# An embedding-interaction kernel: two fields moved from selection by matmul to indirect gather, with a new order of gathers and gram chunks

### What is the reference?

```python
e = jnp.stack([tbl_0[ids[:, 0]], ..., tbl_31[ids[:, 31]]], axis=1)   # 2048 x 32 x 64
gram = jnp.einsum('bnd,bmd->bnm', e, e)
z = gram[:, rows, cols]                # rows, cols = triu_indices(32, k=1): 496 products
h = jnp.concatenate([z, dense_ctx], axis=1)           # 512 wide
h = jnp.maximum(h @ W_top1 + b_top1, 0.0)             # 512
h = jnp.maximum(h @ W_top2 + b_top2, 0.0)             # 256
y = h @ W_top3                                        # 1
```

### What was edited?

Fields 16 and 21, both with tables of 1250 rows, are gathered instead of selected. So eighteen fields are selected (seven pairs of 8 chunks, two pairs of 10, 152 chunks in place of 172) and fourteen are gathered, in four groups in place of three; there are 56 gathers a unit. No gather waits for a selection or a landing any more, and three spacers follow each one. The ids, spread over the partitions, lie in five slots of one pair each in place of one place for every field. In unit 0 they are loaded in two variants, as they are and less half of the field's chunks, and one VectorE instruction there compares both variants with one column of row numbers and so makes two chunks. On TensorE parts of the selection of the next unit and halves of layer 2 stand between gram chunks; in unit 0 all turns of the second round come before the last gram chunk of the first.

```diff
-SELECTED = [7, 8, 9, 11, 12, 15, 17, 18, 20, 22, 24, 25, 27, 28, 16, 21, 23, 29, 30, 31]
+SELECTED = [7, 8, 9, 11, 12, 15, 17, 18, 20, 22, 24, 25, 27, 28, 23, 29, 30, 31]
...
-ALONE = [[], [*range(0, 5), *range(12, 16), *range(46, 48)], [*range(0, 5), *range(11, 15), *range(44, 48)],
-         [*range(0, 3), *range(9, 14)]]
-GATES = [{}, {5: 0, 16: 2}, {5: 0, 15: 2}, {3: 0, 14: 2}]
...
+def in_halves(chunks):
+    step = chunks // 2
+    whole = [[], []]
+    for c in range(step // 2):
+        whole[0].append((2 * c, c, 0, 2))
+    if step % 2:
+        whole[0].append((step - 1, step // 2, 0, 1))
+        whole[1].append((0, step // 2, 1, 1))
+    for c in range(step - step // 2, step):
+        whole[1].append((2 * (c - step + step // 2) + step % 2, c, 0, 2))
+    return whole
+def places(chunks, half):
+    return [c + chunks // 2 * v for _, c, variant, count in half for v in range(variant, variant + count)]
...
-            def load_wide(u, w):
-                if u > 0:
-                    sp.wait_ge(onehot_ready, piece_no(u - 1, w, 1, 1) + 1)
-                sp.dma_start(ids_wide[:, WIDE * w:WIDE * w + WIDE, :],
-                             ids_scratch[u, WIDE * w:WIDE * w + WIDE, :].partition_broadcast(P))\
-                  .then_inc(wide_in[w], 16)
+            def load_wide(u, g):
+                n = wide_no(u, g)
+                if n >= WIDE_SLOTS:
+                    sp.wait_ge(onehot_ready, 4 * (n - WIDE_SLOTS + 1))
+                variants = 2 if u == 0 else 1
+                sp.dma_start(ids_wide[:, n % WIDE_SLOTS, :, 0:variants, :],
+                             ids_scratch[2 * g:2 * g + 2, u, 0:variants, :].partition_broadcast(P))\
+                  .then_inc(wide_in[n % WIDE_SLOTS], 16)
...
+                for g in range(WIDE_SLOTS + 3):
+                    load_wide(u + 1, g)
                 sp.wait_ge(gram_emptied, 2 * emptied_no(u + 1, 0, 0))
                 for s in range(Q):
                     rows_out(u, s, slice(0, P), slice(P * s, P * s + P))
                 rows_back(u)
+                for g in range(WIDE_SLOTS + 3, N_PAIRS):
+                    load_wide(u + 1, g)
                 if u > 0:
                     store(u - 1)
             for r in range(ROUNDS):
...
-            def landed(u, r, x, k, h):
-                so_far = 2 * len(GROUPS[x]) * u + 2 * (k - GROUPS[x].start) + h + 1
-                pool.wait_ge(rows_in[r][x], 16 * so_far)
             for u in range(UNITS):
                 if u < 2:
                     pool.wait_ge(gat_ids_in[u], 16)
                 of_unit = [(r, x, k, h) for r in range(ROUNDS) for x in range(N_TURNS) for k in GROUPS[x] for h in range(2)]
-                for n, (r, x, k, h) in enumerate(of_unit):
+                for r, x, k, h in of_unit:
                     if u > 0 and k == GROUPS[x].start and h == 0:
                         pool.wait_ge(gat_full, gat_no(u - 1, r, x) + 1)
-                    if n in GATES[u]:
-                        pool.wait_ge(onehot_used, piece_no(u, GATES[u][n], 0, 1) + 1)
                     gather(u, r, x, k, h)
-                    if n in ALONE[u]:
-                        landed(u, r, x, k, h)
-                    else:
-                        for _ in range(SPACERS):
-                            spacer()
+                    for _ in range(SPACERS):
+                        spacer()
...
+            dve.wait_ge(half_chunks_ready, len(set(chunks)))
+            nc.vector.tensor_scalar(sel_f16[:, 1, :], sel_ids[:], half_chunks[:, 0:1], None, ALU.subtract)\
+              .then_inc(sel_f16_ready, 1)
...
             def one_hots(u, g, half):
+                w = wide_no(u, g)
                 if half == 0:
-                    dve.wait_ge(wide_in[g], 16 * (u + 1))
+                    dve.wait_ge(wide_in[w % WIDE_SLOTS], 16 * (w // WIDE_SLOTS + 1))
                 for at in range(2):
                     k, n = 2 * g + at, piece_no(u, g, half, at)
                     if n >= RING:
                         dve.wait_ge(onehot_used, n - RING + 1)
-                    c0, c1 = halves[k][half]
-                    for c in range(c0, c1):
-                        last = nc.vector.tensor_scalar(onehot[:, n % RING, c - c0, :], ids_wide[:, k, :],
-                                                       row_ids[chunks[k]][:, c:c + 1], None, ALU.is_equal)
+                    if u > 0:
+                        for place, c in enumerate(places(chunks[k], halves[k][half])):
+                            last = nc.vector.tensor_scalar(
+                                onehot[:, n % RING, place, :], ids_wide[:, w % WIDE_SLOTS, at, 0, :],
+                                row_ids[chunks[k]][:, c:c + 1], None, ALU.is_equal)
+                    for place, c, variant, count in halves[k][half] if u == 0 else []:
+                        last = nc.vector.tensor_scalar(
+                            onehot[:, n % RING, place:place + count, :],
+                            ids_wide[:, w % WIDE_SLOTS, at, variant:variant + count, :],
+                            row_ids[chunks[k]][:, c:c + 1], None, ALU.is_equal)
                     last.then_inc(onehot_ready, 1)
...
-                    select(1, 0)
+                    select(1, 0, (0,))
                     gram(0, 0, 0)
+                    select(1, 0, (1,))
                     gram(0, 0, 1)
                     turn(0, 1, 0)
                     turn(0, 1, 1)
                     gram(0, 0, 2)
+                    for x in range(2, N_TURNS):
+                        turn(0, 1, x)
                     gram(0, 0, 3)
-                    turn(0, 1, 2)
                     select(1, 1, (0,))
                     gram(0, 1, 0)
-                    gram(0, 1, 1)
                     select(1, 1, (1,))
-                    gram(0, 1, 2)
-                    gram(0, 1, 3)
+                    for c in range(1, CHUNKS):
+                        gram(0, 1, c)
...
-                    turn(u, 1, 2)
-                    select(u + 1, 1)
+                    for x in range(2, N_TURNS):
+                        turn(u, 1, x)
+                    select(u + 1, 1, (0,))
                     gram(u, 1, 0)
+                    select(u + 1, 1, (1,))
                     gram(u, 1, 1)
                     layer2(u - 1, 0)
                     gram(u, 1, 2)
+                    layer2(u - 1, 1, range(0, J1 // 2))
                     gram(u, 1, 3)
-                    layer2(u - 1, 1)
+                    layer2(u - 1, 1, range(J1 // 2, J1))
```

More of the change, by code:

```diff
@@ L28 @@
 RING = 4
-WIDE = 2
+WIDE_SLOTS = 5
 STAGE_SLOTS = 4
@@ L65, in piece_no, with wide_no @@
     return 4 * (N_PAIRS * u + g) + 2 * half + at
+def wide_no(u, g):
+    return N_PAIRS * u + g
+def in_halves(chunks):
[11 more added lines that the diff above has]
+    return [c + chunks // 2 * v for _, c, variant, count in half for v in range(variant, variant + count)]
 def pair_row(n, m):
@@ L74, in dlrm_tower_kernel @@
     first_chunk = [sum(chunks[:k]) for k in range(N_SEL)]
-    halves = [((0, c // 2), (c // 2, c)) for c in chunks]
-    half_most = max(b - a for h in halves for a, b in h)
+    halves = [in_halves(c) for c in chunks]
+    half_most = max(chunks) // 2
     pair_chunks = [(first_chunk[2 * g], chunks[2 * g] + chunks[2 * g + 1]) for g in range(N_PAIRS)]
@@ L93, in dlrm_tower_kernel @@
         gat_ids = sb("gat_ids", [P, UNITS * ROUNDS * 2 * N_GAT], I32)
-        sel_ids = sb("sel_ids", [P, N_SEL * BATCH // P], I32)
-        sel_f16 = sb("sel_f16", [P, N_SEL * BATCH // P], F16)
-        ids_wide = sb("ids_wide", [P, N_SEL, UNIT], F16)
+        sel_ids = sb("sel_ids", [N_SEL * UNITS, UNIT], I32)
+        sel_f16 = sb("sel_f16", [N_SEL * UNITS, 2, UNIT], F16)
+        half_chunks = sb("half_chunks", [N_SEL * UNITS, 1], F32)
+        ids_wide = sb("ids_wide", [P, WIDE_SLOTS, 2, 2, UNIT], F16)
         tabs = sb("tabs", [P, sum(chunks), PARTS, DIM], BF16)
@@ L120, in dlrm_tower_kernel @@
         tower_ps = psum("tower_ps", [P, 2, UNIT], F32)
-        ids_scratch = nc.dram_tensor("ids_scratch", (UNITS, N_SEL, UNIT), F16, kind="Internal").ap()
+        ids_scratch = nc.dram_tensor("ids_scratch", (N_SEL, UNITS, 2, UNIT), F16, kind="Internal").ap()
         products = [nc.dram_tensor(f"products{u}", ((FIELDS + 1) * G_PITCH, UNIT), F32, kind="Internal").ap()
@@ L129, in dlrm_tower_kernel @@
         scratch_out = sem("scratch_out")
-        wide_in = [sem(f"wide_in{w}") for w in range(N_SEL // WIDE)]
+        half_chunks_ready = sem("half_chunks_ready")
+        wide_in = [sem(f"wide_in{t}") for t in range(WIDE_SLOTS)]
         stage_in = [sem(f"stage_in{t}") for t in range(STAGE_SLOTS)]
@@ L213, in _ @@
             sp.dma_start(gat_ids[:, 0:first], ids_gat[:, 0:first]).then_inc(gat_ids_in[0], 16)
-            sp.wait_ge(sel_f16_ready, 1)
-            sp.dma_start(ids_scratch.rearrange("u k x -> (u k x)").rearrange("(p x) -> p x", p=P), sel_f16[:])\
+            sp.wait_ge(sel_f16_ready, 2)
```

(44 more changed lines are left out.)

### Where does the old version spend its time?

The page is one execution under the profiler, slowest core; times in us unless marked ns, Lnnn a source line. Parts: engine busy times, 40 slices in busy tenths (PEclk is TensorE's granted clock), DMA queues, the critical chain, the costliest instruction groups (busy, mean ns, idle before and its releaser), DMA issues.

```text
span 465.0 us, 15005 instructions
## 1 busy us (share of the span) xinstructions
PE 403.5 (87%) x6516; PEld 227.8 (49%) x6516; DVE 231.2 (50%) x717; ACT 166.7 (36%) x264; POOL 271.1 (58%) x680
## 2 busy tenths in 40 slices
PE   0787788967779999889799999998799999698998
PEld 0343344554445554455445555554445555355476
DVE  2999999722138886007147888016037884000000
ACT  3356746411044435220153534220154444131222
POOL 7888888737418888426427888327318898400000
PEclk9999999987779999999989999999789999799999
DMA  5944822101056821000067722001057211014620
GB/s 182 369 127 136 286 55 51 42 14 21 19 97 139 231 65 42 16 16 16 16 103 152 213 63 48 18 13 21 14 101 161 48 21 21 16 21 73 123 56 0
DMA packets 38235, 37.50 MB, mean 81 GB/s; under 512 B 13781, under 2 KB 26903, under 8 KB 38042
## 3 DMA queue, kind: packets, MB, share of 16 engines
q1 hardware_dynamic: 31594, 29.04, 24.9%
q0 software_dynamic: 6144, 6.30, 6.8%
q10 hardware_dynamic: 432, 1.21, 0.7%
HBM read 28.45 MB, written 8.09 MB: 79 GB/s over the span
## 4 chain that ended last, share of the span: by engine, by line
PE 74%; DVE 14%; issue 7%; DMA 2%; ACT 2%; DVEq 0%; ACTq 0%
PE sel_ps L501 39%; PE tower_ps L546 12%; PE gram_ps L530 12%; DVE onehot L452 10%; PE tower_ps L556 7%; PE gat_ps L515 2%; DVE tabs L440 2%; DVE work L435 2%; PE tower_ps L564 2%; ACT vecs L316 1%; DMA ids_wide<-ids_scratch 1%; DMA ids_scratch<-sel_f 1%; DMA sel_ids<-in_ids_sel_dram 1%; ACT work L333 0%; ACT tabs L309 0%
## 5 line engine op out<-in xcount | busy, mean ns | idle before, releaser
L501 PE MATMUL sel_ps<-onehot,tabs 128*64 128x512 bf16 x2064 | 237.4, 387 | 31.4 <-DVE onehot L452 16.5
L452 DVE TENSOR_SCALAR onehot<-ids_wide,row_ids 128x512 bf16<-128x512 f16 x688 | 202.5, 365 | 124.5 <-PE sel_ps L501 115.2
L275 POOL DMA_INDIRECT rows<-in_tbl_dram,gat_ids x192 | 195.4, 1018 | 111.9 <-DMA rows<-in_tbl_dram,gat_ids 54.2
L501 PEld LDWEIGHTS sel_ps<-onehot,tabs 128*64 128x64 bf16 x2064 | 125.4, 112 | 139.3 <-issue 42.9
L316 ACT COPY vecs<-sel_ps 64x256 f32<-64x256 f32 x160 | 97.0, 606 | 111.4 <-PE sel_ps L501 68.1
L271 POOL MEMSET spare<- 128x1 f32 x480 | 75.4, 157 | 18.5
L530 PE MATMUL gram_ps<-vecs 64*32 64x32 f32 x4096 | 55.0, 206 | 27.4 <-issue 25.8
L530 PEld LDWEIGHTS gram_ps<-vecs 64*32 64x32 f32 x4096 | 45.1, 109 | 51.1 <-issue 47.9
L546 PE MATMUL tower_ps<-work,w_sb 128*128 128x512 f32 (+1 forms) x160 | 61.1, 527 | 0.0
L459 DVE COPY work<-gram_ps 128x512 f32<-128x512 f32 x8 | 5.2, 688 | 69.1 <-PE gram_ps L530 69.1
L546 PEld LDWEIGHTS tower_ps<-work,w_sb 128*128 128x128 f32 x160 | 29.4, 193 | 19.2 <-issue 17.2
(11 more groups left out here) (13 smaller groups left out, 25.3 us busy)
## 6 DMA issues: line engine op xcount, KB each, us to landing
ids_wide<-ids_scratch SPq DMA_DIRECT2D x40, 256.0 KB
rows<-in_tbl_dram,gat_ids POOLq DMA_INDIRECT x192
products<-work SPq DMA_DIRECT2D x12, 248.0 KB
products<-work SPq DMA_DIRECT2D x24, 120.0 KB
work<-in_packed_dram SPq DMA_DIRECT2D x5, 512.0 KB
work<-products SPq DMA_DIRECT2D x9, 256.0 KB
work<-in_packed_dram SPq DMA_DIRECT2D x3, 640.0 KB
work<-in_packed_dram ACTq DMA_DIRECT2D x2, 512.0 KB
```

Of the source, the lines that this page charges most:

```text
L275: nc.gpsimd.indirect_dma_start(out=rows[:, r, k, h, :], out_offset=None, in_=tables[GATHERED[k]], in_offset=bass.IndirectOffsetOnAxis(ap=g ...
L452: last = nc.vector.tensor_scalar(onehot[:, n % RING, c - c0, :], ids_wide[:, k, :], row_ids[chunks[k]][:, c:c + 1], None, ALU.is_equal)
L501: last[at] = nc.tensor.matmul(sel_ps[DIM * at:DIM * at + DIM, n % 2, :], tabs[:, first_chunk[k] + c, part, :], onehot[:, piece_no(u, g, ha ...
```

### How fast was the old version?

| what | before |
|---|---|
| median of 3 runs | 467.88 us (465.5 to 471.8) |
| the profiled execution, its own time | 467.05 us |
| its span in the trace | 465.0 us |
| mean granted TensorE clock, share of full | 0.956 |
| TensorE (PE) busy | 403.5 us (87%) |
| GpSimd (POOL) busy | 271.1 us (58%) |
| VectorE (DVE) busy | 231.2 us (50%) |
| ScalarE (ACT) busy | 166.7 us (36%) |
| TensorE, share of the chain that ended last | 74% |

### Did it help?

Slower: a run takes 16.9% more time than it did.

The changed kernel takes 547.24 us (median of 10 runs, 544.56 to 550.64) against 468.69 us before (10 runs): a ratio of 1.169, 95% interval 1.164 to 1.174. The profiled execution has a span of 541.1 us, against 465.0.

The account below looks back on a forecast made before the run. TensorE, busy for 87% of the span, was taken to set the time almost everywhere. Gains of 5 us in unit 0, about 6.2 in each other unit and a microsecond or so from fillers took 467.9 to 443 us, range 431 to 457.

Parts of the forecast that it names:

- The step that failed: Gram stretches of units 1 to 3: with fillers between chunks, gram stays unchanged or gets 1 us better per unit.
- all gathers fit under TensorE's time: GpSimd, all units: gathers with three spacers come to some 335 us, at unit 0's pace 401, under TensorE's time.
- The rival: Gathers beside nearly every gram chunk starve it, some 3 us per chunk, or hold turns: about 475 us; slower, chance 0.06.
- Unit 0: First unit: about 5 us gained, not more, as TensorE, ready near 90 us, waits for gathers ending near 100.
- The terms for selection and turns: Units 1 to 3: a ten-chunk pair less saves 6.60 us, added turns cost some 2 us in all; about 6.2 us each.

### Why was the prediction wrong?

The forecast was 443 us, 25 us faster, and the kernel became 79 us slower.

**The main cause.** Gathers that run beside the gram's small matmuls starve TensorE, and the change let them run through most of it. Emptying the two lists that make gathers wait for a selection or their landing in the kernel before, with nothing else changed, took it from 468.2 to 550.5 us, as far as the whole change (547.2). In the changed kernel, leaving the gathers of units 1 to 3 out gave 424.9 us. A chunk of 128 gram matmuls takes 1.22 us alone and, in unit 1, 8.3 us beside gathers.

**The step that failed** was "With fillers in units 1 to 3 I expect gram unchanged or 1 us better per unit". A filler is other work of TensorE's, put between two gram chunks. The step was read from one place of the trace before, where 122 gram matmuls ran through behind a filler. But the gathers beside it waited for their landing and came 2.7 us apart, and in the same trace other chunks behind fillers broke: the four of unit 1's first round took 2.2 to 3.2 us each (186.28 to 189.43 us the first), and the first of unit 3 6.1 us, beside the last gathers. With a gather every 1.52 us, about the first 45 matmuls behind a filler run, and then bursts of some 4 to 20 with gaps of 0.4 to 0.5 us; fillers don't shield the gram, and chunks behind them are whole only where gathers don't run (1.22 us a chunk in the run without them). Units 1 and 2 became 23.1 and 20.9 us longer, not 6 us shorter. That all gathers fit under TensorE's time, as was also said, held (the last one starts at 426.7 of 541.1 us), but it was not what counted.

**The rival was named, and priced too low.** The prediction gave the starved gram 3 us in most of the 32 chunks and 475 us in all; 3 us in 17 chunks are already 51 us, which put on its 443 make 494. Two things were left out besides. A broken chunk costs 7 us more than a whole one, and 5 to 6 more than the chunks of unit 1 before, not 3. And where TensorE ran in such bursts its granted clock fell: to 0.50, the lower of its two levels, from 100 to 120 us, with TensorE busy for 10.9 of these 20 us. So the fillers ran slow as well: eight tower matmuls took 6.43 us in place of 3.63. The trace before already held the warning: in unit 0's gram, where gathers with spacers and without waits ran beside it, two chunks took 10 us (110.2 to 120.2) and the clock was granted at 0.78.

**Unit 0** was to give 5 us. Selection there ended sooner, as the first gram matmul began at 82.1 us in place of 93.0. The last gather of the unit started at 105.32 us, against the forecast of about 100, but TensorE did not stand waiting for it from near 90: held up in the gram, it came to the last turn at 110 us and waited 0.7 us. From its first gram matmul on the unit took 93.5 us to the next unit's third pair of selected fields, before 38.2 us, with gathers beside nearly every chunk of it. So unit 0 lost 44.5 us, the largest part of the whole.

**The terms for selection and turns were right in kind.** A pair of ten chunks still costs 6.6 us and is gone; eight transposes still take 1.02 us. Where no gathers run, from unit 3's third pair to the end, the kernel is 12.5 us faster, more than the 6.2 us forecast: before, gathers ran there too, the first gram chunk of unit 3 took 6.1 us beside the last of them, and the four tower matmuls behind it 3.58 us in place of 1.91.

**Why waits were worth their place.** A gather that waits until it has landed looks slow, 2.6 us and more from one to the next against 1.52. What it bought was gram time. With the waits put back the changed kernel took 497.2 us, still 29 us over before: 56 gathers a unit at 1.52 us are 85 us, and the selection of a unit, the one stretch that bears them, is some 43 us long in unit 1 of the changed kernel (175.6 to 219.1 us). In that run a gram round of unit 1 with 28.13 us of GpSimd's work took 42.6 us, before, with 10.49 us, 25.7. That the gathers of the two added fields make these 29 us is argued from these windows; it was not run by itself.

**What in a gather does it.** Ten memsets in the place of each gather left the kernel at 427.6 us, so GpSimd's small writes don't. Thirty plain transfers of the same size a unit, issued by SyncE every 1.19 us, left gram chunks at 1.22 us but for two single gaps of 0.45 and 0.82 us, so data arriving in rows of that size doesn't; that run took 437.1 us, and what makes its 12 us over the run without transfers is not known. What remains is what only the gather has: GpSimd's making and queueing of it, its own queue, and rows that lie scattered. The Trainium skill, page "DMA: Bandwidth & Descriptors", section "SWDGE vs HWDGE vs iDMA", says that transfers issued from GpSimd have their descriptors computed by its processor and written into rings, while those of SyncE get theirs from hardware; the profile agrees in that it books the gathers to a queue "software_dynamic" and SyncE's transfers to "hardware_dynamic". Only the gathers broke the gram. A plain transfer issued by GpSimd, which would part the making from the scattered rows, was not run.

**How it reaches TensorE** is open. The stalls are booked to nothing that the profile shows, and they hit work with many short instructions and spare work with few long ones, which points to the supply of instructions. With every selection matmul cut in two the kernel took 587.5 us, 40 us more, none of it behind the last gather, and selection then broke into bursts beside gathers too. But parts of that selection ran at full pace beside gathers, and the gram, whose instructions were the same, took 33 us more in that run and the selection only 17, so the path is not settled. On the Trainium skill's page "Runtime: NRT & Kernel Launch", section "Instruction fetch mechanics", instructions are fetched by DMA in blocks of 16 KiB, and crossing a block is "mostly hidden". The page of the changed kernel agrees on the block (49 instruction packets moved 0.80 MB, about 16 KB each). Nor are the gaps such crossings: the 49 packets are one for some 257 of TensorE's 12584 instructions, about one gram chunk, while the chunk of 8.3 us has ten gaps (the run with halved selection, with 3648 more of these instructions, has 14 more packets); and from 160 to 170 us, with thirteen gaps, the profile shows no instruction packet at all. If the supply is the path, then at some later step, which no run here shows.

### What carries over to other kernels?

Before a wait is taken off an engine that is not the bottleneck, look at what the bottleneck does while the freed work runs: here gathers were harmless beside selection (full clock, no gaps) and cost some 7 us a chunk beside the gram. A stretch of many short matmuls with "issue" gaps is the sign; compare the same stretch with and without the neighbour's work before pricing it. And price the clock with the stall: the tower matmuls behind a broken chunk took 6.43 us here in place of 3.63.

### What did the runs show of the hardware?

Beside gathers every 1.52 us a chunk of 128 gram matmuls, with their weight loads, took 8.3 us in unit 1, and 1.22 us without; selection matmuls of 512 columns kept their 5.30 us per 48 in both cases. Halving those to 256 columns cost next to nothing without gathers (15.86 against 15.72 us for three pairs). With TensorE in bursts, and idle some 0.4 us between them, its granted clock fell to 0.50, the lower of its two levels (100 to 120 us, busy for 10.9 of the 20), and was back at 1.00 in the selection that followed (182 to 219 us, busy for 37.0 of the 37). In 10 us with thirteen of these gaps the profile shows no instruction packet (160 to 170 us).
